# A layer norm's second statistics pass: computed from the normalised rows instead of derived from the first pass

## The chip, the cores and the metric

The kernel runs on one core of a Trainium2 chip. The metric is the device time of one execution in microseconds. The kernel before was run three times: median 1006.95 us, lowest 1006.85, highest 1009.72.

## The reference

Two layers over 16 sequences of 256 tokens with 128 channels (4096 tokens). Each layer normalises its input, runs a mixer and a mixture-of-experts block beside it, and adds both to the input. Around the change, at the start of the second layer, it is this:

```python
xn = _layernorm(x, axis=-1)               # (x - mean) / sqrt(var + 1e-5)
x = x + _L1_attn_ref(xn, ...) + _L1_ffn_ref(xn, ...)

# inside _L1_ffn_ref, whose x is the xn above
mu = jnp.mean(x, axis=-1, keepdims=True)
var = jnp.mean((x - mu) ** 2, axis=-1, keepdims=True)
xn = (x - mu) / jnp.sqrt(var + EPS_LN) * gamma + beta      # EPS_LN = 1e-5
logits = xf @ Wg.T + bg                    # xf: xn as rows; then top 2 of 8 experts
return x + out.reshape(b, s, d)            # the block adds its own input
```

So the tokens are normalised once for the mixer, and once more, with gamma and beta, for the experts.

## The kernel before, in words

Tokens lie on partitions: a tile is 128 tokens by 128 channels, four tiles are a group, eight groups are everything. `x` holds the tokens, `work` (`work_all`) the normalised ones, `big` (as `xf`) the experts' input of the second layer.

Each engine has its own program, written out by hand, and runs it strictly in that order; semaphores tie the engines together. There is no scheduler. Between the two layers the programs do this, group by group:

- VectorE (DVE) adds the experts' results to `x` (`combine`, L1087) and takes each tile's statistics with `bn_stats` (L949). `moments(2)` (L956 to L968) turns them into `mean`, `vare` (variance plus 1e-5) and `rstd`. In the middle it waits for ScalarE, which computes exp(-0.5 ln v) (L489, L490); one Newton step follows. L1262 makes the bias -mean*rstd (`ntmp`) and releases `s_norm`.
- ScalarE (ACT) writes the normalised tiles to `work` (`normalise`, L641), two groups ahead and then one for each `xT` copy (L655, L659), which takes the transposed group out of PSUM.
- TensorE (PE) transposes each group of `work` (L714). GpSimd (POOL) adds `work` to `x` (L440).
- The second norm's reciprocal deviation, `rstd2`, is derived and not measured: a row just normalised has mean 0 and variance (vare - 1e-5) * rstd^2. VectorE computes that in L1264 to L1267, ScalarE takes exp(-0.5 ln) of it (L649, L650) between the first two normalised groups and the rest, and VectorE does the Newton step (L1269 to L1272).
- VectorE then makes the experts' input: `scaled` (L1280, four instructions to a group, `work` times `rstd2` times gamma, releasing `s_xf`) and, one group behind, `shifted` (L1288, one instruction to a group, plus beta, releasing `s_gb`).
- For each finished group ScalarE casts it to 16 bits (`rows_high`, L549). From the third group on it first waits for the DMA that sends group g-2 out of the same half of `rows`. GpSimd computes the remainder (`rows_low`, L420) and SyncE sends both to DRAM (L356).
- TensorE transposes each group of `big` (L714 again), ScalarE copies it out (L666), and TensorE multiplies it by the gate (L721): transposes of group g stand ahead of the gate product of group g-1.
- VectorE waits for all gate products (`s_lg`) and adds the gate's bias (L1296). From there it ranks the experts' choices (`route(1)`), and the second layer's blocks follow.

Of the kernel before, what the change touches and what calls it, by code (L numbers as in the profile page):

```python
# [15 lines left out]
ALU = mybir.AluOpType  # L16
ACT = mybir.ActivationFunctionType
# [4 lines left out]
P = 128  # L22
SEQ, SLEN, D = 16, 256, 128
NTOK = SEQ * SLEN
TILES = NTOK // P
GROUPS = 8
TG = TILES // GROUPS
# [7 lines left out]
LN_EPS = 1e-5  # L35
# [43 lines left out]
def build(nc, a, out):  # L79
    ctx = ExitStack()  # L80
    with ctx:
        def sb(name, shape, dt=F32):
            return ctx.enter_context(nc.sbuf_tensor(name, shape, dt))
# [19 lines left out]
        big = sb("big", [P, NTOK])  # L103
# [29 lines left out]
        stats = sb("stats", [P, TILES, 6])  # L133
        mean = sb("mean", [P, TILES])
        vare = sb("vare", [P, TILES])
        rstd = sb("rstd", [P, TILES])
# [40 lines left out]
        s_var, s_rstd = sem("s_var"), sem("s_rstd")  # L177
        s_xn = sem("s_xn")
# [30 lines left out]
        s_xf, s_gb = sem("s_xf"), sem("s_gb")  # L209
# [10 lines left out]
        starts = decay[:, :, :].rearrange("p n (s t) -> p n s t", t=SLEN)[:, :, :, 0:1]  # L220
        count_i, row_i = arena[:, 0:P].bitcast(I32), arena[:, P:P + 1].bitcast(I32)
        at_f = mask[:, :].bitcast(F32).rearrange("p (k q) -> p k q", k=2)
        var2, rstd2, tmp2 = (stats[:, :, :].rearrange("p t c -> p (t c)")[:, i * TILES:(i + 1) * TILES] for i in range(3))
        empty = stats[:, :, :].rearrange("p t c -> p (t c)")[:, 0:BLOCKS]
        hid_f = arena[:, 0:FR * HID].rearrange("p (r c) -> p r c", r=FR)
        hid = arena[:, 0:2 * HID].rearrange("p (r c) -> p r c", r=2)
# [9 lines left out]
        gb = parts_f[:, 3 * D:5 * D].rearrange("p (k d) -> p k d", k=2)  # L236
# [3 lines left out]
        work_all = work[:, :, :].rearrange("p a c -> p (a c)")  # L240
# [10 lines left out]
        def group(g):  # L251
            return bass.ds(g * GC, GC)

        def tile(g, t):
            return bass.ds(g * GC + t * P, P)

        def col(i):
            return bass.ds(i, 1)
# [9 lines left out]
        def turned(par):  # L268

            return ph[:, 0, :] if par else py  # L270
# [209 lines left out]
        def _(e):  # L480
            st = Steps(e, s_act)
# [163 lines left out]
            e.wait_ge(s_norm, 1)  # L645
            normalise(0)
            normalise(1)
            e.wait_ge(s_var, 3)
            st.seq(e.activation(tmp2, var2, ACT.Ln))  # L649
            e.activation(rstd2, tmp2, ACT.Exp, scale=-0.5).then_inc(s_rstd, 1)  # L650
            for pair in range(0, GROUPS // 2 - 1):
                for par in range(2):
                    g = pair * 2 + par
# [3 lines left out]
            for g in range(GROUPS - 2, GROUPS):  # L657
                e.wait_ge(s_xnT, g + (GROUPS + 1))
                e.copy(xT[:, group(g)], turned(g % 2)).then_inc(s_xT, 1)  # L659
            for pair in range(0, GROUPS // 2):  # L660
                for par in range(2):
                    g = pair * 2 + par
                    rows_high(1, g)
                    e.wait_ge(s_xnT, g + (2 * GROUPS + 1))
                    e.wait_ge(s_lg, g + (GROUPS - 1))
                    e.copy(xfT(par), turned(par)).then_inc(s_xT, 1)  # L666
# [272 lines left out]
        def _(e):  # L939
            st = Steps(e, s_dve)  # L940
# [5 lines left out]
            def stats_of(src, g):  # L946

                for t in range(TG):
                    ins = e.bn_stats(stats[:, bass.ds(g * TG + t, 1), :].rearrange("p a c -> p (a c)"),  # L949
                                     src[:, tile(g, t)])  # L950
                return ins
# [186 lines left out]
            for pair in range(0, GROUPS // 2 - 1):  # L1138
                g = pair * 2
# [115 lines left out]
            for turn_ in range(0, GROUPS // BACK):  # L1255
                for q in range(BACK):
# [4 lines left out]

            e.scalar_tensor_tensor(out=ntmp[:, :], in0=mean[:, :], scalar=-1.0, in1=rstd[:, :],  # L1262
                                   op0=ALU.mult, op1=ALU.mult).then_inc(s_norm, 1)
            st.seq(e.tensor_tensor(tmp2, rstd[:, :], rstd[:, :], ALU.mult))  # L1264
            st.seq(e.scalar_tensor_tensor(out=tmp2, in0=vare[:, :], scalar=-LN_EPS, in1=tmp2,
                                          op0=ALU.add, op1=ALU.mult))
            e.tensor_scalar(var2, tmp2, LN_EPS, None, ALU.add).then_inc(s_var, 1)  # L1267
            e.wait_ge(s_rstd, 3)
            st.seq(e.tensor_tensor(tmp2, rstd2, rstd2, ALU.mult))  # L1269
            st.seq(e.tensor_tensor(tmp2, tmp2, var2, ALU.mult))  # L1270
            st.seq(e.tensor_scalar(tmp2, tmp2, -0.5, 1.5, ALU.mult, ALU.add))
            st.seq(e.tensor_tensor(rstd2, rstd2, tmp2, ALU.mult))  # L1272
            e.wait_ge(s_late, 48)

            def scaled(g):

                e.wait_ge(s_xn, g + (GROUPS + 1))
                for t in range(TG):
                    at, i = tile(g, t), g * TG + t
                    ins = e.scalar_tensor_tensor(out=big[:, at], in0=work_all[:, at], scalar=rstd2[:, i:i + 1],  # L1280
                                                 in1=gb[:, 0, :], op0=ALU.mult, op1=ALU.mult)
                ins.then_inc(s_xf, 1)

            def shifted(g):

                e.wait_ge(s_xf, g + 1)
                v = big[:, group(g)].rearrange("p (t c) -> p t c", t=TG)
                e.tensor_tensor(v, v, gb[:, 1, :].unsqueeze(1).to_broadcast([P, TG, D]), ALU.add).then_inc(s_gb, 1)  # L1288

            for g in range(GROUPS):  # L1290
                scaled(g)
                if g > 0:
                    shifted(g - 1)
            shifted(GROUPS - 1)
            e.wait_ge(s_lg, 2 * GROUPS)
            st.seq(e.tensor_tensor(logits[:, :, :], po[:, 0:TILES * NE].rearrange("p (t k) -> p t k", t=TILES),  # L1296
                                   bgate[:, :].unsqueeze(1).to_broadcast([P, TILES, NE]), ALU.add))
# [120 lines left out]
```

## Time and profile before

| | |
|---|---|
| median of three runs | 1006.95 us (1006.85 to 1009.72) |
| the profiled execution | 1006.95 us, of which the span from first to last instruction is 1005.2 us |
| mean granted TensorE clock | 0.807 |
| busy: PE, DVE, ACT, POOL | 707.5, 776.7, 526.9, 436.4 us |
| `moments(2)` begins | 549.33 us |
| bias added to the logits (L1296) | 593.21 us |

The busy time of an engine is an average over stages that have different limits. The change touches only the 40 us from the first norm's statistics to the gate's logits; what is read closely is that stretch: the start times of a few instructions on each engine, and what ended each wait. A start time is in microseconds from the span's start. Duration and distance differ: instructions of one engine overlap a little, so where many follow each other, the distance from start to start is what a reader should count.

### The profile page before, as it was taken

The page shows a single profiled execution, that of the slowest core. Times are in us where ns is not written, and L with a number is a line of the kernel's source. Part 1 is how long each engine was busy: PE and PEld are TensorE (multiplying, and loading weights), DVE is VectorE, ACT ScalarE, POOL GpSimd, SP SyncE. Part 2 cuts the span into 40 slices and gives each one's busy share as a digit, 9 for nine tenths or more (in the row PEclk, how much of TensorE's full clock was granted, in tenths as well). Part 3 has the DMA queues.
Part 4 walks back from the last instruction along what each step waited for, and adds up shares of the span by engine and source line. Part 5 has one row for each costly group of instructions (what it writes and reads, how often), then busy time and mean ns, then how long its engine had stood idle before and what let it go on. Part 6 is the DMA issues. An engine that isn't in the chain of part 4 may idle for free.

```text
span 1005.2 us, 18668 instructions
## 1 busy us (share of the span) xinstructions
PE 707.5 (70%) x5012; PEld 475.6 (47%) x5012; DVE 776.7 (77%) x1640; ACT 526.9 (52%) x1131; POOL 436.4 (43%) x444
## 2 busy tenths in 40 slices
PE   0876176789999999898930562449879789789760
PEld 0432022256556656565620461237657667567550
DVE  4897999989988888888828768456695685785857
ACT  2668422286877777876310820065565574664620
POOL 1355386534444445454210523526456455555320
PEclk9666578699999999999985555569779789798875
DMA  8332033334444444344332020001011111111008
GB/s 242 114 79 85 22 96 93 99 112 124 119 124 115 122 112 125 113 125 111 96 100 85 13 72 1 23 14 36 26 31 31 30 31 29 33 32 28 22 10 251
DMA packets 68658, 78.56 MB, mean 78 GB/s; under 512 B 10354, under 2 KB 43576, under 8 KB 68564
## 3 DMA queue, kind: packets, MB, share of 16 engines
q1 hardware_dynamic: 55124, 57.42, 19.8%
q0 software_dynamic: 9216, 17.85, 7.0%
q10 hardware_dynamic: 4224, 2.10, 0.7%
q8 instruction: 51, 0.84, 0.3%
q14 instruction: 43, 0.35, 0.1%
HBM read 62.39 MB, written 15.99 MB: 78 GB/s over the span
## 4 chain that ended last, share of the span: by engine, by line
PE 42%; DVE 33%; issue 11%; ACT 6%; DMA 2%; POOL 2%; SPq 2%; another core or an unknown queue 1%; DVEq 0%; ACTq 0%; POOLq 0%
PE pb L770 7%; PE pb L915 6%; PE po L815 6%; DVE work L1199 4%; DVE x L1087 3%; PE po L813 3%; PE ph L796 3%; PE pb L906 2%; DVE work L1208 2%; DVE work L1351 2%; PE ph L798 2%; PE ph L797 2%; PE po L820 2%; DVE pb L1191 2%; PE po L822 2%
## 5 line engine op out<-in xcount | busy, mean ns | idle before, releaser
L466 POOL DMA_INDIRECT results<-res,pair_of x144 | 156.3, 1086 | 309.9 <-DVE res L1162 284.1
L594 ACT ACTIVATE arena<-ph,b 128x128 f32<-128x128 f32 x576 | 165.2, 373 | 145.7 <-PE ph L798 87.6
L460 POOL DMA_INDIRECT xrow<-rows,row_of x144 | 159.2, 1106 | 65.8 <-issue 43.0
L1199 DVE TENSOR_TENSOR_SCAN work<-decay,pb 128x512 f32<-128x512 f32 x128 | 154.9, 1210 | 0.1
L770 PE MATMUL pb<-work,idf 128*128 128x512 f32 x256 | 144.4, 655 | 4.4 <-DVE work L1208 3.6
L796 PE MATMUL ph<-xrT,w1h 128*128 128x128 f16 x576 | 124.1, 234 | 25.8 <-issue 14.1
L797 PE MATMUL ph<-xrT,w1h 128*128 128x128 f16 x576 | 122.9, 232 | 0.3 <-issue 0.3
L798 PE MATMUL ph<-xrT,w1l 128*128 128x128 f16 x576 | 122.7, 232 | 0.0
L571 ACT ACTIVATE decay<-big,avec 128x510 f32<-128x510 f32 x128 | 83.0, 710 | 47.0 <-DVE work L1199 46.7
L579 ACT COPY xrT<-px 128x512 f16<-128x512 f16 x72 | 42.4, 588 | 111.1 <-PE px L781 89.0
L1162 DVE COPY res<-po 128x128 f32<-128x128 f32 x144 | 41.2, 286 | 74.4 <-PE po L822 51.9
L813 PE MATMUL po<-b_parts,ones_h 1*128 x288 | 48.0, 231 | 57.3 <-DVE res L1162 56.1
L1191 DVE TENSOR_TENSOR pb<-work,pb 128x512 f32<-128x512 f32 x128 | 87.8, 687 | 0.3
L796 PEld LDWEIGHTS ph<-xrT,w1h 128*128 x576 | 58.1, 101 | 59.4 <-issue 48.1
L815 PE MATMUL po<-w2f,arena 128*128 x576 | 84.3, 290 | 0.0
L288 POOL TENSOR_SCALAR arena<-count_h,mask 128x72 bf16<-128x72 bf16 x88 | 56.8, 646 | 51.8 <-DVE eid L1065 37.4
L1177 DVE TENSOR_TENSOR arena<-arena 128x512 f16<-128x512 f32 x72 | 49.3, 685 | 34.4 <-ACT arena L602 34.4
L815 PEld LDWEIGHTS po<-w2f,arena 128*128 128x128 f32 x576 | 70.5, 193 | 5.9 <-issue 0.2
L756 PE MATMUL pb<-parts,pick 96*128 96x512 bf16 x128 | 52.2, 411 | 25.2 <-DVE work L1199 16.0
L822 PE MATMUL po<-w,arena 128*128 x288 | 68.5, 251 | 0.0
L820 PE MATMUL po<-w,arena 128*128 x288 | 68.2, 251 | 0.0
L821 PE MATMUL po<-w,arena 128*128 x288 | 67.8, 249 | 0.0
(206 smaller groups left out, 1539.1 us busy)
## 6 DMA issues: line engine op xcount, KB each, us to landing
work<-c_rows SPq DMA_DIRECT2D x64, 256.0 KB
c_ring<-c_rows SPq DMA_DIRECT2D x64, 256.0 KB
decay<-in_w SPq DMA_DIRECT2D x24, 256.0 KB, 3.1
rows<-rows SPq DMA_DIRECT2D x16, 256.0 KB, 2.3
decay<-results SPq DMA_DIRECT2D x16, 256.0 KB, 3.9
big<-results SPq DMA_DIRECT2D x16, 256.0 KB, 4.7
xrow<-rows,row_of POOLq DMA_INDIRECT x144
results<-res,pair_of POOLq DMA_INDIRECT x144
```

The source lines that it names most:

```text
L460: e.indirect_dma_start(xrow[:, b % XR, :], None, rows_dram[l], bass.IndirectOffsetOnAxis(row_of[:, b:b + 1], 0)).then_inc(s_row[b % XR], 16)
L466: e.indirect_dma_start(res_dram[l], bass.IndirectOffsetOnAxis(pair_of[:, b:b + 1], 0), res[:, b % RR, :], None, bounds_check=NRES - 1, oob ...
L594: ins = e.activation(dst[:, c * P:(c + 1) * P], ph[:, b % 2, c * P:(c + 1) * P], ACT.Gelu, bias=b1[:, col(en * HC + (l * NE * HC + c))])
L770: e.matmul(py, idf[:, :], work[:, 4 + n % 2, :], start=(n == 0), stop=(n == NS - 1))\
L796: e.matmul(o, w1h[:, w], xh, start=True, stop=False)
L797: e.matmul(o, w1h[:, w], xl, start=False, stop=False)
L798: ins = e.matmul(o, w1l[:, w], xh, start=False, stop=True)
L815: ins = e.matmul(o, hid_f[:, b % FR, c * P:(c + 1) * P], w2f[:, bass.ds(en * HID + c * D, D)], start=False, stop=(c == HC - 1))
L820: e.matmul(o, hl, w2_all[:, bass.ds(w, D)], start=False, stop=False)
L822: ins = e.matmul(o, hh, w2_all[:, bass.ds(w + D, D)], start=False, stop=(c == HC - 1))
L1191: e.tensor_tensor(pb[:, at % 3, :], dx, pb[:, at % 3, :], ALU.mult).then_inc(s_bx, 1)
L1199: e.tensor_tensor_scan(work[:, 2 + n % 2, :], decay[:, n, :], pb[:, at % 3, :], 0.0, ALU.mult, ALU.add).then_inc(s_scan, 1)
```

## The change

`rstd2` and its two helpers are gone. VectorE takes `bn_stats` of the normalised rows in `work`, one group after the other as ScalarE finishes them, and calls `moments(3)` on the result, which writes `mean`, `vare`, `ntmp` and `rstd` again. ScalarE's part of it, `rstd_of(3)`, stands behind all of its normalising and `xT` copies. The experts' input is made by `experts_input` in two steps of four instructions to a group: step 0 subtracts the mean and multiplies by gamma, step 1 multiplies by `rstd` and adds beta.

```diff
@@ ScalarE
             normalise(0)
             normalise(1)
-            e.wait_ge(s_var, 3)
-            st.seq(e.activation(tmp2, var2, ACT.Ln))
-            e.activation(rstd2, tmp2, ACT.Exp, scale=-0.5).then_inc(s_rstd, 1)
             for pair in range(0, GROUPS // 2 - 1):
...
                 e.copy(xT[:, group(g)], turned(g % 2)).then_inc(s_xT, 1)
+            rstd_of(3)
             for pair in range(0, GROUPS // 2):
@@ VectorE
-            st.seq(e.tensor_tensor(tmp2, rstd[:, :], rstd[:, :], ALU.mult))
-            st.seq(e.scalar_tensor_tensor(out=tmp2, in0=vare[:, :], scalar=-LN_EPS, in1=tmp2,
-                                          op0=ALU.add, op1=ALU.mult))
-            e.tensor_scalar(var2, tmp2, LN_EPS, None, ALU.add).then_inc(s_var, 1)
-            e.wait_ge(s_rstd, 3)
-            st.seq(e.tensor_tensor(tmp2, rstd2, rstd2, ALU.mult))
-            st.seq(e.tensor_tensor(tmp2, tmp2, var2, ALU.mult))
-            st.seq(e.tensor_scalar(tmp2, tmp2, -0.5, 1.5, ALU.mult, ALU.add))
-            st.seq(e.tensor_tensor(rstd2, rstd2, tmp2, ALU.mult))
+            for g in range(0, GROUPS):
+                e.wait_ge(s_xn, g + (GROUPS + 1))
+                st.done(stats_of(work_all, g))
+            st.wait()
+            moments(3)
             e.wait_ge(s_late, 48)
 
-            def scaled(g):
-
-                e.wait_ge(s_xn, g + (GROUPS + 1))
+            def experts_input(g, step):
+
                 for t in range(TG):
-                    at, i = tile(g, t), g * TG + t
-                    ins = e.scalar_tensor_tensor(out=big[:, at], in0=work_all[:, at], scalar=rstd2[:, i:i + 1],
-                                                 in1=gb[:, 0, :], op0=ALU.mult, op1=ALU.mult)
-                ins.then_inc(s_xf, 1)
-
-            def shifted(g):
-
+                    at, i = tile(g, t), col(g * TG + t)
+                    if step == 0:
+                        ins = e.scalar_tensor_tensor(out=big[:, at], in0=work_all[:, at], scalar=mean[:, i],
+                                                     in1=gb[:, 0, :], op0=ALU.subtract, op1=ALU.mult)
+                    else:
+                        ins = e.scalar_tensor_tensor(out=big[:, at], in0=big[:, at], scalar=rstd[:, i],
+                                                     in1=gb[:, 1, :], op0=ALU.mult, op1=ALU.add)
+                return ins
+
+            experts_input(0, 0).then_inc(s_xf, 1)
+            for g in range(0, GROUPS - 1):
+                experts_input(g + 1, 0).then_inc(s_xf, 1)
                 e.wait_ge(s_xf, g + 1)
-                v = big[:, group(g)].rearrange("p (t c) -> p t c", t=TG)
-                e.tensor_tensor(v, v, gb[:, 1, :].unsqueeze(1).to_broadcast([P, TG, D]), ALU.add).then_inc(s_gb, 1)
-
-            for g in range(GROUPS):
-                scaled(g)
-                if g > 0:
-                    shifted(g - 1)
-            shifted(GROUPS - 1)
+                experts_input(g, 1).then_inc(s_gb, 1)
+            e.wait_ge(s_xf, GROUPS)
+            experts_input(GROUPS - 1, 1).then_inc(s_gb, 1)
```

VectorE's program before, from the bias of the first norm on (`stats` also holds the derived variance and `rstd2`; `parts` holds gamma and beta):

```order
L1262 SCALAR_TENSOR_TENSOR ntmp<-mean,rstd 128x32
L1264 TENSOR_TENSOR stats<-rstd 128x32
L1265 SCALAR_TENSOR_TENSOR stats<-vare,stats 128x32
L1267 TENSOR_SCALAR stats<-stats 128x32
L1269 TENSOR_TENSOR stats<-stats 128x32
L1270 TENSOR_TENSOR stats<-stats 128x32
L1271 TENSOR_SCALAR stats<-stats 128x32
L1272 TENSOR_TENSOR stats<-stats 128x32
L1280 SCALAR_TENSOR_TENSOR big<-work,stats,parts 128x128 x8
L1288 TENSOR_TENSOR big<-big,parts 128x512
L1280 SCALAR_TENSOR_TENSOR big<-work,stats,parts 128x128 x4
```

The same place now (its line numbers are the changed kernel's; L946 is `bn_stats`, L953 to L959 are the first half of `moments`):

```order
L1259 SCALAR_TENSOR_TENSOR ntmp<-mean,rstd 128x32
L946 BN_STATS stats<-work 128x6 x32
L953 TENSOR_TENSOR mean<-stats 128x32
L954 TENSOR_TENSOR ntmp<-stats 128x32
L955 TENSOR_TENSOR ntmp<-ntmp 128x32
L956 TENSOR_TENSOR vare<-stats 128x32
L957 TENSOR_SCALAR mean<-mean 128x32
L958 TENSOR_SCALAR vare<-vare 128x32
L959 SCALAR_TENSOR_TENSOR vare<-ntmp,vare 128x32
```

Between the bias and the experts' input there now stand 32 statistics instructions over the whole of `work` and eleven small ones; before there were seven small ones. The experts' input itself, behind the last Newton instruction (L965), reads on VectorE now:

```order
L965 TENSOR_TENSOR rstd<-rstd,ntmp 128x32
L1273 SCALAR_TENSOR_TENSOR big<-work,mean,parts 128x128 x8
L1276 SCALAR_TENSOR_TENSOR big<-big,rstd,parts 128x128 x4
L1273 SCALAR_TENSOR_TENSOR big<-work,mean,parts 128x128 x4
L1276 SCALAR_TENSOR_TENSOR big<-big,rstd,parts 128x128 x4
```

Each group has eight instructions over 128 elements where it had four of them and one over 512; the first group is finished by the twelfth instruction. On ScalarE the program before was, from the first norm's Exp on:

```order
L490 ACTIVATE rstd<-ntmp 128x32
L641 ACTIVATE work<-x,ntmp,rstd 128x128 x8
L649 ACT_TABLE_LOAD
L649 ACTIVATE stats<-stats 128x32
L650 ACT_TABLE_LOAD
L650 ACTIVATE stats<-stats 128x32
L655 COPY xT<-pb 128x512
L641 ACTIVATE work<-x,ntmp,rstd 128x128 x4
```

Now the two activations and their table loads stand behind the last `xT` copy (L655 in the changed kernel), ahead of the first 16-bit cast (L548):

```order
L651 COPY xT<-ph 128x512
L640 ACTIVATE work<-x,ntmp,rstd 128x128 x4
L655 COPY xT<-pb 128x512
L655 COPY xT<-ph 128x512
L488 ACT_TABLE_LOAD
L488 ACTIVATE ntmp<-vare 128x32
L489 ACT_TABLE_LOAD
L489 ACTIVATE rstd<-ntmp 128x32
L548 CAST rows<-big 128x4x128
```

The count of ScalarE's instructions is the same. TensorE's, GpSimd's and SyncE's programs are unchanged.

## Rows read from the trace of the kernel before

**Rows 1.** The page: span, and the chain that ended last by engine.

```profile
span 1005.2 us, 18668 instructions
PE 42%; DVE 33%; issue 11%; ACT 6%; DMA 2%; POOL 2%; SPq 2%; another core or an unknown queue 1%; DVEq 0%; ACTq 0%; POOLq 0%
```

**Rows 2.** Windows: bounds, length, busy of PE, PEld, DVE, ACT, POOL, clock, DMA.

```profile
560.80:573.00 12.20, 6.51 (x25) 4.51 (x26) 12.18 (x21) 11.69 (x29) 8.70 (x6) 0.50 0.00 1
573.00:593.20 20.20, 20.17 (x97) 19.56 (x95) 10.82 (x20) 9.43 (x17) 10.22 (x9) 0.50 0.36 105
```

**Rows 3.** PE's timeline: start, duration, what; in brackets idle time before and releaser.

```profile
572.98 1.06 PE L714 MATMUL pb<-idf,big 128*128 128x128 f32 x4
...
586.41 1.09 PE L714 MATMUL pb<-idf,big 128*128 128x128 f32 x4
...
589.75 3.42 PE L721 MATMUL po<-gate,arena 128*128 128x8 f32 x16
```

**Rows 4.** DVE's timeline, first norm's moments, wait for ScalarE, experts' input.

```profile
549.33 0.22 DVE L956 TENSOR_TENSOR mean<-stats 128x32 f32<-128x32 f32 x1
552.51 0.19 DVE L965 TENSOR_TENSOR ntmp<-rstd 128x32 f32<-128x32 f32 x1 [1.83 <-ACT rstd L490]
553.41 0.19 DVE L1262 SCALAR_TENSOR_TENSOR ntmp<-mean,rstd 128x32 f32<-128x32 f32 x1
559.93 0.19 DVE L1269 TENSOR_TENSOR stats<-stats 128x32 f32<-128x32 f32 x1 [5.79 <-ACT stats L650]
560.82 3.21 DVE L1280 SCALAR_TENSOR_TENSOR big<-work,stats,parts 128x128 f32<-128x128 f32 x8
593.21 0.42 DVE L1296 TENSOR_TENSOR logits<-po,bgate 128x256 f32<-128x256 f32 x1 [9.39 <-PE po L721]
```

**Rows 5.** ACT's timeline from the table load before the first norm's Ln.

```profile
508.60 1.28 ACT L489 ACT_TABLE_LOAD   x1
550.71 0.23 ACT L489 ACTIVATE ntmp<-vare 128x32 f32<-128x32 f32 x1 [40.83 <-DVE vare L962]
...
553.63 3.19 ACT L641 ACTIVATE work<-x,ntmp,rstd 128x128 f32<-128x128 f32 x8 [1.15 <-DVE ntmp L1262]
556.83 1.28 ACT L649 ACT_TABLE_LOAD   x1
558.13 0.23 ACT L649 ACTIVATE stats<-stats 128x32 f32<-128x32 f32 x1
...
559.67 0.23 ACT L650 ACTIVATE stats<-stats 128x32 f32<-128x32 f32 x1
559.80 0.57 ACT L655 COPY xT<-pb 128x512 f32<-128x512 f32 x1
...
570.35 1.67 ACT L641 ACTIVATE work<-x,ntmp,rstd 128x128 f32<-128x128 f32 x4
573.22 0.59 ACT L659 COPY xT<-ph 128x512 f32<-128x512 f32 x1 [0.73 <-PE ph L714]
573.71 0.62 ACT L549 CAST rows<-big 128x512 f16<-128x512 f32 x1
578.49 0.62 ACT L549 CAST rows<-big 128x512 f16<-128x512 f32 x1 [2.67 <-DMA rows<-rows]
```

**Rows 6.** DVE's timeline, the last statistics before the first norm's moments.

```profile
548.43 0.87 DVE L949 BATCH_NORM_STATS2 stats<-x 128x6 f32<-128x128 f32 x4
```

**Rows 7.** DVE's timeline, single instructions of the experts' input.

```profile
575.76 1.24 DVE L1280 SCALAR_TENSOR_TENSOR big<-work,stats,parts 128x128 f32<-128x128 f32 x1
576.92 0.34 DVE L1280 SCALAR_TENSOR_TENSOR big<-work,stats,parts 128x128 f32<-128x128 f32 x1
577.18 0.34 DVE L1280 SCALAR_TENSOR_TENSOR big<-work,stats,parts 128x128 f32<-128x128 f32 x1
```

**Rows 8.** POOL's timeline, the 16-bit remainders.

```profile
574.40 2.44 POOL L420 TENSOR_TENSOR rows<-big,rows 128x512 f16<-128x512 f32 x2 [1.01 <-ACT rows L549]
```

**Rows 9.** Windows of the second layer's blocks, columns as in rows 2.

```profile
680.00:960.00 280.00, 235.53 (x2088) 185.25 (x2087) 198.55 (x288) 162.25 (x394) 143.15 (x122) 0.86 0.11 29
```

More of the change, by code:

```diff
@@ L222, in build @@
         at_f = mask[:, :].bitcast(F32).rearrange("p (k q) -> p k q", k=2)
-        var2, rstd2, tmp2 = (stats[:, :, :].rearrange("p t c -> p (t c)")[:, i * TILES:(i + 1) * TILES] for i in range(3))
         empty = stats[:, :, :].rearrange("p t c -> p (t c)")[:, 0:BLOCKS]
```

## The prediction

> **What bounds the kernel now.** I read the page first: 1005.2 us of span, the chain that ended last divided among several engines [rows 1]. No engine is the bound of the whole, so an average says nothing about this change; the stretch it touches does. Next I read windows of that stretch. From 560.8 to 573.0 us ScalarE is busy 11.69 of 12.20 us, normalising and copying; VectorE is busy too, but it is making the experts' input beside that, and nobody waits for it. From 573.0 to 593.2 TensorE is busy 20.17 of 20.20 us, VectorE only 10.82 [rows 2]. Last, the timelines: TensorE's first transpose of the experts' input starts at 572.98, directly behind the last one of the normalised rows, and the last gate product ends at 589.75 + 3.42 = 593.17 [rows 3]. VectorE waits 9.39 us for it and adds the bias at 593.21 [rows 4]. So the chain here is: moments, ScalarE's eight groups, TensorE's transposes and gate products of the same eight groups of `big`, L1296. VectorE's scaling and shifting is hidden under the other two. What follows L1296 is left alone by the change: if L1296 comes later by D, I take the end to come later by D.
>
> **What goes.** Seven small VectorE instructions, of which four stand behind the 5.79 us wait for ScalarE [rows 4]: worth nothing to the chain by themselves, as VectorE is covered there. On ScalarE two table loads and two activations go from between group 1 and the first copy. They filled 556.83 to 559.80 [rows 5]; neighbours overlap by about 0.1 us, so the copies and the six remaining groups start 3.1 us earlier. Normalising ended at 570.35 + 1.67 = 572.02 [rows 5]; it now ends at 568.9. That is a real gain of 3.1 us on ScalarE, but TensorE cannot use it, since its next work, the transposes of `big`, now hangs on VectorE.
>
> **What comes: the statistics.** 32 `bn_stats`; a group's four take 0.87 us [rows 6]. ScalarE delivers a group every 2 us, so seven of eight groups are hidden and the last is not: 568.9 + 0.1 + 0.87 = 569.9. The first half of `moments` took from 549.33 to ScalarE's Ln at 550.71, 1.38 us [rows 4, 5]: `vare` is ready at 571.3. GpSimd is then still adding the last group to `x`; if this blocks one of the small instructions as it does below, 571.3 becomes 572.2 at the most.
>
> **ScalarE's part.** The last `xT` copy was at 573.22 [rows 5]; 3.1 earlier is 570.1, ending at 570.7. The table load for Ln does not wait for its operand: before the first norm it ran at 508.60 while Ln came at 550.71 [rows 5]. So it runs from 570.7 to 572.0, and Ln starts at 572.0, not at 571.3; VectorE's 0.7 us of slack covers most of the blocking just named. From Ln to Exp 1.54 us (558.13 to 559.67), from Exp to VectorE 0.26 (559.67 to 559.93), from there to the end of the Newton step 0.90 (552.51 to 553.41) [rows 4, 5]: the experts' input starts at 572.0 + 1.54 + 0.26 + 0.90 = 574.7. It was 560.82 [rows 4]: 13.9 later.
>
> The Trainium skill, "ScalarE: Activation LUTs", What ACT_TABLE_LOAD costs, adds a drain of about 1.38 us to each load's 1.28. The rows show Ln 0.02 us behind the end of its load (556.83 + 1.28 = 558.11, then 558.13) [rows 5], so here no such drain is on view. By the page two drains would put 2.8 us more on the sum; by the rows none.
>
> **The experts' input.** One of its instructions follows another after 0.26 us (576.92 to 577.18), but after 1.16 us (575.76 to 576.92) when GpSimd works on two operands in SBUF [rows 7, 8]. Two remainders of GpSimd fill 574.40 to 576.84 and the slow instruction at 575.76 lies in them; so each remainder costs VectorE 1.16 - 0.26 = 0.90 us. I take this for all instructions of steps 0 and 1, since both read two tensors in SBUF as L1280 did.
>
> The Trainium skill, "SBUF — State Buffer", on the shared port pair, gives the rule: a VectorE instruction with two SBUF inputs and a GpSimd instruction that reads SBUF exclude each other for a whole instruction, one with a single SBUF input is left alone. The trace agrees with the first half (0.34 against 1.24 us for one form). By the second half `bn_stats` beside GpSimd's additions to `x` would keep its 0.87 us for four; were it blocked, the last group would come 0.9 later.
>
> Before the change VectorE had five instructions to a group; now it has eight, 8 x 0.26 = 2.1 us, and with one remainder of GpSimd 3.0 us. TensorE needs, from the first transpose of `big` to the last product, 20.2 us for eight groups, 2.5 a group. So VectorE becomes slower than TensorE, and sets the pace. The sum:
>
> - group 0 is ready after twelve instructions: 574.7 + 3.1 = 577.8, plus 0.1 for the end of the last; TensorE, idle since its transposes at about 570, starts at 578.0;
> - group 6 is ready after 60 instructions and six remainders (those of groups 0 to 5): 574.7 + 15.6 + 5.4 + 0.1 = 595.8; group 7 follows within 2 us, under TensorE's work;
> - from TensorE's transposes of group 6 to L1296 it was 593.21 - 586.41 = 6.80 us without a gap [rows 3, 4]: L1296 comes at 602.6.
>
> D = 602.6 - 593.21 = 9.4 us. ScalarE waits for a DMA before a cast: two casts apart it was 573.71 to 578.49, 4.8 us for two groups [rows 5], less than the 6.0 of VectorE's new pace, so this does not bind. The profiled execution took 1006.95 us, the median of the runs: 1006.95 + 9.4 = 1016.4 us.
>
> The term that the trace shows least is the blocking over a whole pipeline of eight groups. Its lower bound is 0 for each remainder: then VectorE needs 2.1 us a group and TensorE sets the pace again. Its upper bound is the whole duration of a remainder, 1.22 us: six of them add 1.9 to the sum. I take 0.90, the distance between the rows. TensorE's clock is 0.50 of full speed, 1.2 GHz, in both halves of the stretch [rows 2]; its work is the same there and comes less densely, so I leave its durations.
>
> **Rivals.**
> - *TensorE keeps the pace.* If the remainders fall where VectorE is idle or cost it little, L1296 = 578.0 + 20.2 = 598.2, D = 5.0, 1012.0 us. For it: instructions at full speed stand directly behind the blocked one [rows 7]. Against it: VectorE will have no idle time between groups 0 and 7, so each remainder must meet it.
> - *GpSimd is the one shut out.* With VectorE's instructions gapless, a remainder may wait until VectorE is through, 574.7 + 64 x 0.26 = 591.3. Then the third group's cast waits for the first group's send: 591.3 + 4.1 (GpSimd's 574.40 to the cast at 578.49) = 595.4, and two groups take 4.8 from there: casts of group 6 at 605.0, of 7 a microsecond later, copy and last product 2.4: 608.4, D = 15.2, 1022.2 us. For it: the copies stand behind the casts in ScalarE's order. Against it: the two remainders from 574.40 on got through in 1.22 us each beside L1280 [rows 7, 8].
> - *ScalarE's part is longer*: drains, or a load that does start only with its operand (0.6 more). D = 10 to 12.2, up to 1019.2 us.
> - *Not slower: the blocks get a better clock.* All else being as forecast, TensorE's granted clock in the second layer's blocks, 0.86 on the mean between 680 and 960 us [rows 9], would have to rise. With TensorE's 42% of the chain [rows 1], 118 us of these 280, a mean of 0.94 gives back 118 x (1 - 0.86/0.94) = 10.0 us, and the kernel would take 1006.4 us. It decides from a mean of about 0.94. For it: the clock there moves between its levels, and a shift of 9 us moves the work against it. Against it: the same work in the same order has the same pauses, which come later by D with everything else.
>
> **How the numbers follow.** Forecast 0.65; TensorE's pace 0.15; GpSimd shut out 0.08; longer ScalarE 0.09; better clock 0.03. The time is the first's, 1016.4 us. The range goes from just under TensorE's pace, 1011.8, to just above the long ScalarE case, 1019.8; outside are GpSimd shut out, the better clock, and 0.05 of tails. What the measurement can tell from no change is about 0.3%, 3 us: all cases but the last lie above it, and the last within it or, with 0.01, under it. Slower 0.96, same 0.03, faster 0.01.
>
> **What would show it.** In the changed kernel's timelines: the last normalised group at 568.9; Ln at 572.0, its load already done; the first step-0 instruction near 574.7; TensorE idle from about 570 to 578.0, and then idle again before each transpose of `big`, waiting for VectorE; groups 3.0 us apart; step instructions of 0.34 and of 1.24 us, one of the latter for each of GpSimd's remainders; L1296 at 602.6 and all later marks displaced equally. Transposes 2.5 us apart speak for TensorE's pace; remainders bunched behind VectorE for GpSimd shut out. The prediction is wrong if L1296 is before 598, or if the end moves by another amount than L1296 does.

## The result: slower, and by more than forecast

The changed kernel took 1023.25 us (median of four runs, 1023.01 to 1023.41) against 1006.9 us for the kernel before (median of four): 16.35 us more, ratio 1.0155 with a 95% interval of 1.0138 to 1.0173. The forecast was 1016.4 us, 9.4 more, with a range up to 1019.8. The direction was right, the size was not, and the time lies outside the range.

Begin with the stretch, not with the whole. VectorE's timeline of the changed kernel, from the bias of the first norm (L1259) to the bias added to the logits (L1288):

```profile
548.79 0.19 DVE L1259 SCALAR_TENSOR_TENSOR ntmp<-mean,rstd 128x32 f32<-128x32 f32 x1
...
564.35 0.87 DVE L946 BATCH_NORM_STATS2 stats<-work 128x6 f32<-128x128 f32 x4 [1.15 <-ACT work L640]
...
570.12 2.19 DVE L1273 SCALAR_TENSOR_TENSOR big<-work,mean,parts 128x128 f32<-128x128 f32 x8
572.22 1.13 DVE L1276 SCALAR_TENSOR_TENSOR big<-big,rstd,parts 128x128 f32<-128x128 f32 x4
573.27 1.14 DVE L1273 SCALAR_TENSOR_TENSOR big<-work,mean,parts 128x128 f32<-128x128 f32 x4
...
584.82 2.19 DVE L1276 SCALAR_TENSOR_TENSOR big<-big,rstd,parts 128x128 f32<-128x128 f32 x8
604.98 0.42 DVE L1288 TENSOR_TENSOR logits<-po,bgate 128x256 f32<-128x256 f32 x1 [17.98 <-PE po L718]
```

From bias to bias it is 604.98 - 548.79 = 56.2 us; before it was 593.21 - 553.41 = 39.8 [rows 4]. The difference is 16.4 us, and so, to 0.1 us, is that of the medians; so the loss lies in this stretch. But look at the steps: four of them always take 1.13 us, never a slow one among them, where before one of four was held by GpSimd [rows 7]. VectorE is through at 587.0, early, and then waits 17.98 us. GpSimd's timeline says why:

```profile
564.39 1.27 POOL L439 TENSOR_TENSOR x<-x,work 128x512 f32<-128x512 f32 x1 [0.75 <-ACT work L640]
574.09 13.93 POOL L419 TENSOR_TENSOR rows<-big,rows 128x512 f16<-128x512 f32 x1 [8.43 <-ACT rows L548]
```

The first remainder, an instruction of 1.2 us, lasts 13.93 us: it waits from its request until VectorE's last step has ended at 587.0, and ends 1.0 us later. Call this the lock-out. Everything behind it stands in a row, as ScalarE's timeline shows, where the third group's cast waits for the DMA that sends the first group out:

```profile
567.42 0.23 ACT L488 ACTIVATE ntmp<-vare 128x32 f32<-128x32 f32 x1
...
573.39 0.62 ACT L548 CAST rows<-big 128x512 f16<-128x512 f32 x1 [4.20 <-DVE big L1276]
...
590.40 0.62 ACT L548 CAST rows<-big 128x512 f16<-128x512 f32 x1 [13.14 <-DMA rows<-rows]
590.92 0.58 ACT L663 COPY arena<-pb 128x512 f32<-128x512 f32 x1
...
598.85 0.62 ACT L548 CAST rows<-big 128x512 f16<-128x512 f32 x1 [1.40 <-DMA rows<-rows]
599.97 0.62 ACT L548 CAST rows<-big 128x512 f16<-128x512 f32 x1
601.77 0.58 ACT L663 COPY arena<-ph 128x512 f32<-128x512 f32 x1 [1.18 <-PE ph L711]
```

The copy that TensorE needs stands behind that cast. TensorE's timeline:

```profile
573.41 1.11 PE L711 MATMUL pb<-idf,big 128*128 128x128 f32 x4 [7.92 <-DVE big L1276]
575.51 1.12 PE L711 MATMUL ph<-idf,big 128*128 128x128 f32 x4 [0.99 <-DVE big L1276]
...
591.55 1.87 PE L718 MATMUL po<-gate,arena 128*128 128x8 f32 x8 [10.01 <-ACT arena L663]
```

It stops for 10.01 us and then has six groups of gate products left, with the transposes between them, 13.4 us without a gap, up to L1288. Windows of the same kernel (length, busy of PE, PEld, DVE, ACT, POOL, clock, DMA) show the handover: VectorE full and GpSimd "busy" with one instruction; then VectorE and TensorE idle while GpSimd finishes its two remainders; then TensorE:

```profile
570.10:587.00 16.90, 7.14 (x32) 6.34 (x32) 16.88 (x64) 2.41 (x4) 12.91 (x1) 0.50 0.00 1
587.00:591.50 4.50, 0.00 (x0) 0.00 (x0) 0.01 (x1) 1.10 (x2) 2.53 (x3) 0.50 0.40 117
591.50:605.00 13.50, 13.39 (x64) 13.30 (x64) 0.02 (x1) 5.72 (x11) 6.41 (x6) 0.50 0.40 117
```

A warning about the single profile: its execution took only 1015.58 us, 7.7 less than the median of the four timed ones. Its span is 8.6 us longer than before, made of 4.6 less ahead of the stretch, 16.4 more in it and 3.2 less behind it. Windows of the parts ahead and behind (columns as above; in each pair the first row is of before, the second of the changed kernel):

```profile
0.00:553.41 553.41, 401.39 (x2418) 232.25 (x2418) 465.88 (x946) 313.99 (x625) 234.40 (x260) 0.86 0.39 110
0.00:548.79 548.79, 395.85 (x2418) 229.55 (x2418) 465.11 (x945) 313.46 (x625) 233.01 (x260) 0.87 0.40 111
```

```profile
593.21:1005.20 411.99, 277.17 (x2466) 217.90 (x2466) 286.37 (x647) 184.65 (x446) 180.57 (x168) 0.77 0.14 38
604.98:1013.80 408.82, 274.19 (x2466) 215.71 (x2466) 286.43 (x647) 184.38 (x446) 180.79 (x168) 0.76 0.14 39
```

TensorE does the same number of instructions there in 5.5 and 3.0 us less, while the other engines' busy time hardly moves. In single windows its granted clock differs: between 20 and 40 us the mean was 0.84 of full speed before and 1.00 in the changed kernel:

```profile
20.00:40.00 20.00, 14.57 (x42) 6.36 (x42) 14.41 (x32) 8.92 (x16) 6.00 (x5) 0.84 0.60 204
20.00:40.00 20.00, 17.27 (x44) 7.90 (x45) 13.78 (x30) 9.12 (x16) 5.72 (x5) 1.00 0.60 203
```

The means over the whole parts (0.86 and 0.87, 0.77 and 0.76) do not settle that the clock is the reason. On the chip of the experiments the unchanged kernel spread over 996.65 to 1007.15 us in 31 executions of one series. The stretch from bias to bias does not spread: two profiles of the changed kernel gave 56.19 and 56.20 us. The experiments are therefore read by that stretch first, and by the median of several executions second. e5, e8, e9, e10 and e11 were executed once each and are read by the stretch alone.

### The profile page after: what moved, and what is told of

Its sections match the earlier page's. It is cut to its first block, busy times and chain, and to the rows that moved or that the text cites. A ratio compares the mean times of both kernels' runs of the same rounds, so it can differ in the third digit from the quotient of the medians.

```text
span 1013.8 us, 18728 instructions
## 1 busy us (share of the span) xinstructions
PE 699.5 (69%) x5012; PEld 470.6 (46%) x5012; DVE 777.8 (77%) x1700; ACT 526.4 (52%) x1131; POOL 445.8 (44%) x444
## 4 chain that ended last, share of the span: by engine, by line
PE 40%; DVE 34%; issue 12%; ACT 6%; POOL 3%; DMA 2%; SPq 1%; another core or an unknown queue 1%; DVEq 0%; ACTq 0%; POOLq 0%
PE pb L767 7%; PE po L812 6%; PE pb L912 6%; DVE work L1196 5%; DVE x L1084 3%; PE ph L793 3%; PE po L810 3%; DVE work L1205 2%; DVE work L1343 2%; PE ph L795 2%; PE ph L794 2%; DVE pb L1188 2%; PE po L817 2%; PE pb L903 2%; PE po L819 1%
## 5 line engine op out<-in xcount | busy, mean ns | idle before, releaser
L767 PE MATMUL pb<-work,idf 128*128 128x512 f32 x256 | 140.7, 638 | 5.2 <-DVE work L1205 4.4
L287 POOL TENSOR_SCALAR arena<-count_h,mask 128x72 bf16<-128x72 bf16 x88 | 56.2, 640 | 52.6 <-DVE eid L1062 37.8
L1174 DVE TENSOR_TENSOR arena<-arena 128x512 f16<-128x512 f32 x72 | 49.2, 684 | 32.0 <-ACT arena L601 31.1
```

The costliest lines, as they stand in the source:

```text
L767: e.matmul(py, idf[:, :], work[:, 4 + n % 2, :], start=(n == 0), stop=(n == NS - 1))\
```

## The experiments

All stretches at a glance, from the start of the first norm's bias to the start of the logits' bias; each is the difference of two starts in VectorE's timeline:

| kernel | stretch, us | against before | longest remainder, us |
|---|---|---|---|
| before | 593.21 - 553.41 = 39.8 | | 1.6 |
| changed | 604.98 - 548.79 = 56.2 | +16.4 | 13.9 |
| e1_turns | 601.65 - 550.81 = 50.8 | +11.0 | 1.3 |
| e2_one_wide | 593.82 - 547.52 = 46.3 | +6.5 | 1.9 |
| e3_no_read | 602.39 - 556.59 = 45.8 | +6.0 | 0.5 (memset) |
| e4, e12 no_scalar_trip | 589.63 - 552.92 = 36.7 | -3.1 | 1.8 |
| e5_steps_only | 593.03 - 547.73 = 45.3 | +5.5 | 7.9 |
| e6_gap | 599.24 - 549.61 = 49.6 | +9.8 | 1.3 |
| e7_after_again | 604.30 - 548.10 = 56.2 | +16.4 | 13.9 |
| e8_narrow_add | 597.04 - 549.29 = 47.8 | +8.0 | 2.1 |
| e9_wide_step | 602.74 - 549.63 = 53.1 | +13.3 | 11.2 |
| e10_late1 | 604.81 - 548.65 = 56.2 | +16.4 | 13.8 |
| e11_late2 | 610.73 - 554.58 = 56.2 | +16.4 | 13.8 |

### The same kernel again

> The changed kernel once more, beside the others and with more executions. Theory A: the stretch from the first norm's bias to the logits' bias is 56.2 us again, with one remainder of GpSimd of 13 to 15 us, and the time is 16 us above the kernel before. Rival, the remainder met an unlucky moment in the one profile: here it gets in earlier, the stretch is 50 to 54 us and the time 10 to 14 above.

The stretch was 56.2 us again, the first remainder took 13.93 us, and the ratio of times was 1.0187, interval 1.0145 to 1.0229, with medians of 1022.39 (6 executions) and 1001.94 us (11). The lock-out is no accident of one profile. These medians are 20.4 us apart and not 16.4; whole executions fix the loss only to some us either way.

### Give GpSimd its turn

```diff
             for g in range(0, GROUPS - 1):
                 experts_input(g + 1, 0).then_inc(s_xf, 1)
+                if g > 0:
+                    e.wait_ge(s_rlo, GROUPS + g)
                 e.wait_ge(s_xf, g + 1)
                 experts_input(g, 1).then_inc(s_gb, 1)
```

> The changed kernel with one wait more: ahead of step 1 of group g, VectorE waits for GpSimd's remainder of group g-1. Theory A, GpSimd is shut out: the one remainder that lasted 13.9 us lasted so because VectorE's two-operand instructions left no opening; with a turn for each remainder, every remainder lasts 1.1 to 1.3 us, a group takes VectorE about 3.3 us (2.1 of steps, 1.2 of waiting), the bias is added about 7 us after the last group is ready, and the time falls by 4 to 6 us, to about 1018. Theory B, the remainder is slow by itself when it reads the new input (its source tile or place): the first one still lasts over 10 us, VectorE now waits for it, and the time stays at 1023 or rises.

The stretch fell from 56.2 to 50.8 us, 5.4 less, by making VectorE wait. GpSimd's timeline of e1_turns, and one of VectorE's groups:

```profile
576.10 1.33 POOL L419 TENSOR_TENSOR rows<-big,rows 128x512 f16<-128x512 f32 x1 [8.43 <-ACT rows L548]
579.34 1.33 POOL L419 TENSOR_TENSOR rows<-big,rows 128x512 f16<-128x512 f32 x1 [1.90 <-ACT rows L548]
```

```profile
575.29 1.14 DVE L1273 SCALAR_TENSOR_TENSOR big<-work,mean,parts 128x128 f32<-128x128 f32 x4
577.47 1.14 DVE L1276 SCALAR_TENSOR_TENSOR big<-big,rstd,parts 128x128 f32<-128x128 f32 x4 [1.04 <-POOL rows L419]
```

The remainder reads the same tile at the same place as in the changed kernel and takes 1.33 us, so theory B (slow by itself) falls. The ratio of times to the kernel before was 1.0083, interval 1.0051 to 1.0115.

### Let GpSimd write only

```diff
                 hi, lo = (rows[:, g % 2, :, k * D:(k + 1) * D] for k in range(2))
-                e.tensor_tensor(lo, (xf if l else xn)[:, g * TG:(g + 1) * TG, :], hi, ALU.subtract).then_inc(s_rlo, 1)
+                if l == 1:
+                    e.memset(lo, 0.0).then_inc(s_rlo, 1)
+                    return
+                e.tensor_tensor(lo, xn[:, g * TG:(g + 1) * TG, :], hi, ALU.subtract).then_inc(s_rlo, 1)
```

> The changed kernel with GpSimd's eight remainders of the second layer's rows replaced by a memset of the same half of the row tile, so GpSimd writes and reads nothing; the low 16 bits of these rows are left out. Theory A with the exclusion on reads: the memsets last well under 1 us each, VectorE's steps stay 0.34 us, TensorE keeps the pace, the time is 1011 to 1013. If a GpSimd instruction that only writes is shut out as well: the first memset lasts over 10 us and the time stays at 1021 to 1023.

GpSimd's timeline of e3_no_read, its first two memsets:

```profile
581.86 0.53 POOL L420 MEMSET rows<- 128x512 f16 x1 [8.40 <-ACT rows L551]
583.96 0.53 POOL L420 MEMSET rows<- 128x512 f16 x1 [1.57 <-ACT rows L551]
```

They go through in 0.53 us under the same gapless stream of VectorE, which keeps 1.13 us for four steps. So it is the instruction that reads that is shut out. The Trainium skill's rule ("SBUF — State Buffer", Who interferes with whom: an instruction of VectorE with two SBUF inputs excludes a GpSimd instruction that reads SBUF, not one that only writes) is borne out by this pair of kernels, 13.93 us against 0.53.

This run also measures the change without the lock-out: 45.8 us, 6.0 more than before, where TensorE keeps the pace. Of the 16.4 us the lock-out is thus worth 56.2 - 45.8 = 10.4. The ratio of times to the kernel before was 1.0069, interval 1.0040 to 1.0097.

### One wide addition instead of step 1

The experts' input as before the change (four scalings by `rstd` and gamma, one addition of beta over 512 columns), behind the new statistics; the second mean's subtraction is left out.

```diff
-            experts_input(0, 0).then_inc(s_xf, 1)
...
+            for g in range(GROUPS):
+                scaled(g)
+                if g > 0:
+                    shifted(g - 1)
+            shifted(GROUPS - 1)
```

> The changed kernel with the experts' input made as before the change, from the new statistics: four scalings of 128 columns and one addition over 512 for each group (the subtraction of the second mean is left out). Theory A1, an opening for GpSimd is at the wide addition: remainders get in there as they did before the change, TensorE keeps the pace, and the time is 1011 to 1013. Theory A2, only VectorE being idle lets GpSimd in: VectorE is through 3.5 us sooner than in the changed kernel (13.1 us of instructions for 16.8), GpSimd's first remainder lasts about 10 us, and the time is 1018 to 1020.

VectorE's and GpSimd's timelines of e2_one_wide:

```profile
572.61 0.68 DVE L1280 TENSOR_TENSOR big<-big,parts 128x512 f32<-128x512 f32 x1
573.21 2.94 DVE L1272 SCALAR_TENSOR_TENSOR big<-work,rstd,parts 128x128 f32<-128x128 f32 x4
```

```profile
572.37 3.10 POOL L419 TENSOR_TENSOR rows<-big,rows 128x512 f16<-128x512 f32 x2 [7.98 <-ACT rows L548]
```

GpSimd asks at 572.37, waits out the addition, goes in behind it and holds the scalings up, 2.94 us for 1.13. The stretch was 46.3 us: A1 holds. VectorE is held more here than in the changed kernel, and the stretch is 9.9 us shorter. The ratio of times to the kernel before was 1.0044, interval 1.0013 to 1.0075.

### Length or form

e8_narrow_add makes step 1 four plain additions of beta over 128 columns (the multiplication by the reciprocal deviation is left out). e9_wide_step makes it one three-operand instruction over 512 (the first tile's deviation stands for all four).

```diff
-                        ins = e.scalar_tensor_tensor(out=big[:, at], in0=big[:, at], scalar=rstd[:, i],
-                                                     in1=gb[:, 1, :], op0=ALU.mult, op1=ALU.add)
+                        ins = e.tensor_tensor(big[:, at], big[:, at], gb[:, 1, :], ALU.add)
```

```diff
+                if step == 1:
+                    v = big[:, group(g)].rearrange("p (t c) -> p t c", t=TG)
+                    return e.scalar_tensor_tensor(out=v, in0=v, scalar=rstd[:, col(g * TG)],
+                                                  in1=gb[:, 1, :].unsqueeze(1).to_broadcast([P, TG, D]),
+                                                  op0=ALU.mult, op1=ALU.add)
```

> The changed kernel with step 1 as four plain additions of beta over 128 columns each (two tensors, no scalar; the multiplication by the reciprocal deviation is left out). If an instruction's length decides whether GpSimd gets in behind it: still shut out, one remainder of 13 to 15 us, stretch 56 us. If the form decides (addition of two tensors against the three-operand form): it gets in at the additions, remainders under 2.5 us, stretch 46 to 50 us.

> The changed kernel with step 1 as one three-operand instruction over 512 columns, with the reciprocal deviation of the group's first tile for all four (the other three's own are left out). If length decides: GpSimd gets in behind the wide instruction, remainders under 2.5 us, stretch 46 to 47 us as with one wide addition. If form decides: shut out for as long as VectorE works, about 10 to 11 us, stretch 51 to 53 us.

GpSimd's first remainders, of e8_narrow_add and then of e9_wide_step:

```profile
574.35 2.14 POOL L419 TENSOR_TENSOR rows<-big,rows 128x512 f16<-128x512 f32 x1 [8.19 <-ACT rows L548]
576.45 1.20 POOL L419 TENSOR_TENSOR rows<-big,rows 128x512 f16<-128x512 f32 x1
```

```profile
574.55 11.22 POOL L419 TENSOR_TENSOR rows<-big,rows 128x512 f16<-128x512 f32 x1 [8.04 <-ACT rows L548]
```

The form decided, not the length. Narrow additions let GpSimd in, and its remainders stay under the 2.5 us expected: the first takes 2.14 us, about 1 us of it waiting through all four additions, and the next step 0 is the one held. Wide three-operand steps keep it out until VectorE ends, stretch 53.1 where 51 to 53 was expected.

### An instruction with one SBUF input in between

```diff
                 experts_input(g + 1, 0).then_inc(s_xf, 1)
+                e.bn_stats(spare[:, g, :], work_all[:, tile(0, 0)])
                 e.wait_ge(s_xf, g + 1)
```

> The changed kernel with one instruction more in each of seven groups, between step 0 of the next group and step 1 of this one: a bn_stats of one tile into a spare buffer, which has a single SBUF input. Theory A (GpSimd gets in wherever VectorE's stream has an instruction that does not need the second operand's port): each remainder starts at that instruction, lasts under 2 us, delays VectorE by 0.9, a group takes 3.2 to 3.5 us, and the stretch from the first norm's bias to the logits' bias is 50 to 51 us (56.2 in the changed kernel, 39.8 before). Rival: only a wait of VectorE lets it in; the first remainder lasts 14 to 15 us and the stretch is 57 to 58 us.

VectorE's timeline of e6_gap around one such instruction, and GpSimd's:

```profile
575.34 0.29 DVE L1284 BATCH_NORM_STATS2 spare<-work 128x6 f32<-128x128 f32 x1
575.54 1.83 DVE L1277 SCALAR_TENSOR_TENSOR big<-big,rstd,parts 128x128 f32<-128x128 f32 x4
```

```profile
575.10 1.33 POOL L420 TENSOR_TENSOR rows<-big,rows 128x512 f16<-128x512 f32 x1 [8.61 <-ACT rows L549]
578.10 1.33 POOL L420 TENSOR_TENSOR rows<-big,rows 128x512 f16<-128x512 f32 x1 [1.66 <-ACT rows L549]
```

A useless instruction, which moves the next one by 0.2 us in each group, shortens the stretch by 6.6 us. The remainder goes in at it, VectorE is held by 0.7 us behind it (1.83 us for 1.13), and the groups are 3.0 us apart; the stretch is 49.6 us, all three a little under what was expected. The ratio of times to the kernel before was 1.0137, interval 1.0090 to 1.0183 (4 executions), against 1.0187 for the changed kernel beside it; these intervals overlap, so the gain is shown for the stretch and not for the whole time.

### Does the moment of the request matter

In the kernel before there are requests that went in between two three-operand instructions. GpSimd's timeline of before, two additions to `x`, each asked 0.1 to 0.2 us after such an instruction's start (561.88 and 565.83):

```profile
561.99 1.36 POOL L440 TENSOR_TENSOR x<-x,work 128x512 f32<-128x512 f32 x1 [3.84 <-ACT work L641]
...
566.03 1.28 POOL L440 TENSOR_TENSOR x<-x,work 128x512 f32<-128x512 f32 x1 [0.28 <-ACT work L641]
```

```diff
                     e.wait_ge(s_gb, g + 1)
+                    for k in range(1):          # 2 in e11_late2
+                        e.copy(late[:, g:g + 1, k], avec[:, 0:1])
```

> The changed kernel with one instruction more on ScalarE ahead of each 16-bit cast of the second layer: a copy of one column into a spare tile, which makes cast and remainder some 0.1 to 0.2 us later. In the changed kernel the first remainder asks 0.03 us after the start of a three-operand instruction (574.09 against 574.06) and waits for all of them. Theory P, the moment decides: asking 0.1 us or more after such a start, GpSimd goes in between two of them (as at 561.99 and 566.03 in the kernel before, 0.11 and 0.20 after a start), lasts under 1.5 us, and so do those of the next groups; stretch from bias to bias 48 to 51 us. Rival F, the form alone decides: the first remainder lasts 13 us or more wherever it asks, stretch 56 us.

> The same with two such copies ahead of each cast, so cast and remainder come 0.2 to 0.4 us later than in the changed kernel. Theory P: what decides is again the distance of the request from the last start, modulo 0.26 us: over 0.1 it goes in at once, under 0.1 it waits until VectorE is through (or until a request falls well). Rival F: 13 us or more, stretch 56 us.

The requests now came 0.11 us (574.04 against 573.93) and 0.20 us (580.06 against 579.86) after a start. GpSimd's remainder in e10_late1 and in e11_late2:

```profile
574.04 13.84 POOL L420 TENSOR_TENSOR rows<-big,rows 128x512 f16<-128x512 f32 x1 [8.52 <-ACT rows L551]
```

```profile
580.06 13.76 POOL L420 TENSOR_TENSOR rows<-big,rows 128x512 f16<-128x512 f32 x1 [8.61 <-ACT rows L551]
```

Theory P falls. Three different moments gave the same lock-out. The other way round, the next kernel has a request only 0.01 us after a step's start (560.36 against 560.35) that went in at the next boundary.

### The steps without the statistics

The kernel before with the two-step form and the derived second deviation; the mean's subtraction is left out.

```diff
+                    if step == 0:
+                        ins = e.scalar_tensor_tensor(out=big[:, at], in0=work_all[:, at], scalar=mean[:, i:i + 1],
+                                                     in1=gb[:, 0, :], op0=ALU.bypass, op1=ALU.mult)
+                    else:
+                        ins = e.scalar_tensor_tensor(out=big[:, at], in0=big[:, at], scalar=rstd2[:, i:i + 1],
+                                                     in1=gb[:, 1, :], op0=ALU.mult, op1=ALU.add)
```

> The kernel before (derived second deviation, no statistics of the normalised rows) with the experts' input in two steps of four three-operand instructions to a group; step 0 multiplies by gamma without subtracting the mean. It takes the second part of the change alone, while the statistics alone with one wide addition made the stretch 6.5 us longer. If the step form carries the lock-out by itself: GpSimd's additions to x and remainders have instructions of over 3 us, and the stretch is 44 to 50 us (39.8 before). If the lock-out needs the late start of the whole: all of GpSimd's instructions stay under 2.5 us and the stretch is 40 to 42 us.

GpSimd's timeline of e5_steps_only, two of the additions to `x`, and the first remainders:

```profile
558.34 1.41 POOL L440 TENSOR_TENSOR x<-x,work 128x512 f32<-128x512 f32 x1 [0.66 <-ACT work L641]
560.36 1.45 POOL L440 TENSOR_TENSOR x<-x,work 128x512 f32<-128x512 f32 x1 [0.61 <-ACT work L641]
...
568.73 2.43 POOL L420 TENSOR_TENSOR rows<-big,rows 128x512 f16<-128x512 f32 x2 [0.95 <-ACT rows L549]
573.06 9.03 POOL L420 TENSOR_TENSOR rows<-big,rows 128x512 f16<-128x512 f32 x2 [1.91 <-ACT rows L549]
```

The form alone brings a lock-out, 7.92 us for the third remainder, and 5.5 us on the stretch. The statistics with a wide addition (e2) cost 6.5. Together they cost 16.4, which is 4.4 more than the sum: with both, the lock-out starts at the first remainder and covers the whole of a stream that starts later.

But this kernel also has eight GpSimd instructions that went in between three-operand steps, six additions and two remainders, so neither is the form the whole rule. What sets the two kinds apart in these traces is how long VectorE's steps had run without being held: a request that went in between two such steps came at most four steps behind the last one held, or behind the first (561.99 in the kernel before); those shut out came seven (573.06 here), twelve (574.55 in e9_wide_step) and fifteen behind (574.09 in the changed kernel). That is an observation on few cases, not a cause shown; no kernel varied it alone. One rival can be put aside: here, unlike in the changed kernel, VectorE waits for ScalarE's semaphore ahead of each group's step 0, and the lock-out ran past two such places, at 574.64 and 576.74.

### A version with a shorter stretch than both

Second reciprocal deviation by one Newton step from 1 on VectorE, no trip to ScalarE:

```diff
-            e.tensor_scalar(var2, tmp2, LN_EPS, None, ALU.add).then_inc(s_var, 1)
-            e.wait_ge(s_rstd, 3)
...
+            st.seq(e.tensor_scalar(rstd2, tmp2, -0.5, 1.5 - 0.5 * LN_EPS, ALU.mult, ALU.add))
```

> The kernel before with the second reciprocal deviation by one Newton step from 1 on VectorE (the variance of a normalised row is 1 less a part of about 1e-5), without ScalarE's two activations and two table loads. If ScalarE's normalising is what TensorE waits for in the kernel before, as I read it, the loads' 3.1 us come off the chain: 1003.8. If VectorE or GpSimd takes over the pace at once (scaling now starts about 5 us sooner and meets GpSimd's additions), the time stays within 1 us of 1006.9.

> The kernel before without ScalarE's part in the second deviation, once more with more executions. The stretch was 3.1 us shorter in the first look (36.7 for 39.8) while the times could not be told apart. Theory: nothing behind the stretch gives it back, stretch 36.7 again, and the median is 2 to 4 us under the kernel before. Rival: the blocks behind it absorb the gain, and the medians agree within 1 us.

The stretch is 36.7 us in both profiles (e12: 591.23 - 554.52), 3.1 less than before, what the two table loads and activations took. In the times: ratio 0.9994, interval 0.9960 to 1.0027, in the first series, and 0.9969, 0.9935 to 1.0002, in the second, with medians of 999.05 (12 executions) and 1003.7 us (17). The gain in the stretch is plain; that it reaches the end is not shown, since both intervals hold 1.

## Why the prediction was wrong, step by step

- *What bounds the stretch before, and what goes.* Right. e4 and e12 took away ScalarE's 3.1 us and the stretch became 3.1 us shorter.
- *Statistics and ScalarE's part.* Right to 0.1 us. Counted from the first norm's bias, the forecast had ScalarE's Ln at 572.0 - 553.4 = 18.6, the first step at 21.3 and TensorE's restart at 24.6 us. Measured: 18.6, 21.3 and 24.6 (567.42, 570.12 and 573.41 less 548.79). Ln's table load did run ahead of its operand, and no drain stood behind a load. Beside GpSimd's additions `bn_stats` kept 0.87 us for four.
- *The step that failed: "each remainder costs VectorE 0.90 us".* This term, 5.4 us in the sum, measured 0, since GpSimd never gets in while VectorE works; VectorE's groups came 2.1 us apart and not 3.0. In its place stood the lock-out, 10.4 us of the stretch: the cost went to GpSimd, 13.9 us for one instruction, and over the row tile's DMA and ScalarE's order to TensorE. I read the price of the exclusion from rows in which GpSimd had won [rows 7], and did not ask what let it win. In the kernel before, a plain addition stood in each group (L1288), and the remainder that began at 574.40 [rows 8] asked while it ran.
- *The rival "GpSimd is the one shut out"* had the right mechanism and 1022.2 us against 1023.25 measured, and the closeness of the number is partly luck. Counted from the first norm's bias it had VectorE's end at 37.9 and the third group's cast at 42.0 us; measured 38.2 and 41.6. It then let the casts, 4.8 us for two groups, set the end, with 2.4 us behind the last one. The casts came 4.2 us apart (594.63 and 598.85 behind 590.40), and TensorE set the end: its 13.4 us without a gap ended 5.0 us after the last cast (599.97). One link was too long and one too short. The rival had a chance of 0.08. What I held against it, that two remainders got through in 1.22 us each beside L1280, was a row of a stream with openings.
- *TensorE's pace*, had it held, was sized 5.0 and measured 6.0 (e3). With group 1 ready 2.1 us after group 0, the second transposes no longer follow at once (581.21 and 583.31 in e3's timeline; before, 572.98 and a microsecond later), and the first gate products start 3.0 us after the first transposes (584.22) where they started 1.9 after them (574.87).
- *Had the turns been shared as forecast*, the stretch would have been 602.6 - 553.4 = 49.2; e6, where they are shared, has 49.6. The sum was sound on a premise that the kernel does not meet. That the two are so close is partly luck: in e6 a group pays 0.2 us for the extra instruction and 0.7 for being held, which add up to the 0.9 forecast for being held alone.
- *What follows L1296* moved with it as far as can be told: 16.4 us in the stretch and 16.35 in the medians. That these agree to 0.1 us is luck too, as the profiled execution ended only 8.6 us later than before and the medians of e7 lie 20.4 apart. The clock of the later blocks gave nothing that could be told from the spread of executions.

## What to carry to other kernels

When two engines exclude each other, ask who waits, not only how long: the price in a trace belongs to the side that lost there, and a change of instruction form on the other engine can turn it round. A faster or denser stream on the engine that is not late can starve the helper that the late engine depends on; one cheap instruction of another kind, or a wait, in each round can be worth more than it costs (in e6 0.2 us in each group, and the stretch 6.6 us shorter). And where executions differ by more than the effect, measure the stretch between two marks on each side of the change.

## What the runs showed of the hardware

- A GpSimd instruction with two SBUF inputs took 13.9 us where it takes 1.2 alone: it waited some 12.8 us, through 48 boundaries between VectorE's three-operand instructions (`scalar_tensor_tensor` on two SBUF tensors); there was no turn-taking. The record shows the wait as busy time: GpSimd looks 12.91 us busy in a window in which it was held.
- Plain additions of two SBUF tensors (`tensor_tensor`) also hold it off while they follow each other (four in a row, about 1 us), but it went in when the form changed behind them; a `bn_stats` let it in as well. A memset was not held at all, 0.53 us.
- That it also went in between three-operand instructions in the kernel before and in e5_steps_only, at most four steps behind the last one held or the first, stays unexplained.
